# Transposing the normalised input of each batch group through memory and VectorE instead of TensorE

## The diff under test

x0 of groups 2 to 7 (those that the loop passes prepare) is no longer turned over by PE. SP writes x0 of group g + 1 to a scratch tensor x0_rows in memory (two DMAs of 256 KB), waits until they have landed, and reads it back in four DMAs, one for each block of 32 features, so that in tile x0q each block of 32 nodes by 32 features lies on the right partitions and columns, but is itself not yet turned. Each run of bytes in these reads is 32 floats, 128 bytes. DVE then turns the 32 by 32 blocks with its block transpose, one instruction for each batch (128x512), behind items 9 and 14, into tile x0t. High and low parts are taken from x0t in SBUF instead of a PSUM bank. PE's wait for the low parts moves from before node product 2 to the first GT products of the next pass. Groups 0 and 1 are turned over by PE as before.

```diff
--- before.py
+++ after.py
@@ -42,7 +42,7 @@
 RING = 6
 
 
-def build(nc, x, adj, alpha, w, d, fc_w, fc_b, router_w, w1, b1, w2, b2, comb_rows, out):
+def build(nc, x, adj, alpha, w, d, fc_w, fc_b, router_w, w1, b1, w2, b2, comb_rows, x0_rows, out):
     B, N, D = x.shape
     E = router_w.shape[0]
     NT = N // P
@@ -91,6 +91,8 @@
         xg = sb("xg", [P, NT, GB, D])
         x0 = sb("x0", [P, NT, GB, D])
         x0s = sb("x0s", [P, 2, NT, GB, D], F32R)
+        x0q = sb("x0q", [P, GB, N])
+        x0t = sb("x0t", [P, GB, N])
         GT = sb("GT", [P, GB, BABY, 2, N], F32R)
         y1s = GT[:, 1].rearrange("p i s n -> p (i s n)")[:, 0:2 * T * D] \
             .rearrange("p (s t b c) -> p s t b c", s=2, t=NT, b=GB)
@@ -171,6 +173,7 @@
         x0_ready = sem("x0_ready")
         x0_hi, x0_lo = sem("x0_hi"), sem("x0_lo")
         x0t_mm, x0t_hi, x0t_lo = sem("x0t_mm"), sem("x0t_hi"), sem("x0t_lo")
+        x0_kept, x0q_in, x0_turned = sem("x0_kept"), sem("x0q_in"), sem("x0_turned")
         gt_mm, gt_hi, gt_lo = sem("gt_mm"), sem("gt_hi"), sem("gt_lo")
         q_mm, q_ready = sem("q_mm"), sem("q_ready")
         y2_hi, y2_lo = sem("y2_hi"), sem("y2_lo")
@@ -212,6 +215,7 @@
         REP_ITEMS = [0, 2, 6, 8, 14]
         REP_BANK, REP_PE = [3, 7], 6
         Z_SCALE, Z_ITEM = 4, 10
+        X0_TURN = [9, 14]
         UP_BANK, SUM_BANK = [4, 5, 6], [0, 1]
         X0_BANK, X0_SETUP = [0, 5], [6, 7]
         CREP_BANK, FR_BANK, V2_BANK = [1, 2, 3], [2, 0, 7], 2
@@ -282,7 +286,22 @@
                 src = comb_rows[bass.ds(h, 1), b, e:e + count, :].rearrange("o e n -> (o e) n").partition_broadcast(P)
                 sp.dma_start(dst, src).then_inc(rep_in[k], 16)
 
-            def expert_weights(h, g=None):
+            def keep_x0(g):
+
+                sp.wait_ge(x0_ready, g + 1)
+                for b in range(GB):
+                    sp.dma_start(x0_rows[b].rearrange("(t p) c -> p t c", p=P), x0[:, :, b, :]).then_inc(x0_kept, 16)
+
+            def blocks_of_x0(g):
+
+                sp.wait_ge(x0_kept, 32 * (g - 1))
+                sp.wait_ge(x0t_lo, GB * g)
+                blocks = x0_rows.rearrange("b (i q) (j a) -> j q (b i) a", q=32, a=32)
+                for j in range(4):
+                    sp.dma_start(x0q[32 * j:32 * (j + 1), :, :].rearrange("p b (i a) -> p (b i) a", a=32),
+                                 blocks[j]).then_inc(x0q_in, 16)
+
+            def expert_weights(h, g=None, more=False):
 
                 sp.wait_ge(ct_copied, h + 1)
                 for b in range(GB):
@@ -296,8 +315,12 @@
                 if g is not None:
                     replicate(h, 0, 2, 0, 0)
                     replicate(h, 1, 4, 0, 2)
+                    if more:
+                        keep_x0(g + 1)
                     sp.wait_ge(y1_add, NT * g + NT)
                 replicate(h, 2, 2, 0, 6)
+                if more:
+                    blocks_of_x0(g + 1)
                 if g is not None:
                     sp.wait_ge(h8_mm, NT * g + NT)
                 replicate(h, 3, 6, 1, 0)
@@ -309,11 +332,11 @@
             sp.dma_start(w12_raw[:, 1], w2.rearrange("e f c -> f e c")).then_inc(w12_in, 16)
             next_x(2)
             with sp.Fori(1, GROUPS - 2) as g:
-                expert_weights(g - 1, g)
+                expert_weights(g - 1, g, True)
                 next_x(g + 2)
                 store(g - 1)
             for g in range(GROUPS - 2, GROUPS):
-                expert_weights(g - 1, g)
+                expert_weights(g - 1, g, g < GROUPS - 1)
                 store(g - 1)
             expert_weights(GROUPS - 1)
             store(GROUPS - 1)
@@ -392,6 +415,12 @@
                 for b in range(GB):
                     act.wait_ge(x0t_mm, GB * g + b + 1)
                     high(GT[:, b, 0, 0, :], bank[banks[b]][:, :]).then_inc(x0t_hi, 1)
+
+            def high_turned(g):
+
+                for b in range(GB):
+                    act.wait_ge(x0_turned, GB * (g - 2) + b + 1)
+                    high(GT[:, b, 0, 0, :], x0t[:, b, :]).then_inc(x0t_hi, 1)
 
             def high_gt(g, k, turn):
 
@@ -489,7 +518,7 @@
                         high_z(g, 1)
                 item_high(h, ITEMS - 1)
                 if more:
-                    high_x0t(g + 1)
+                    high_turned(g + 1)
                 elif g is not None:
                     route_tanh(g)
                 copy_sum(h, 1)
@@ -608,6 +637,16 @@
             def low_x0t(g, b, banks=X0_BANK):
                 dve.wait_ge(x0t_hi, GB * g + b + 1)
                 low(GT[:, b, 0, 1, :], bank[banks[b]][:, :], GT[:, b, 0, 0, :]).then_inc(x0t_lo, 1)
+
+            def turn_x0(g, b):
+                if b == 0:
+                    dve.wait_ge(x0q_in, 64 * (g - 1))
+                    dve.wait_ge(x0t_lo, GB * g)
+                v.transpose(x0t[:, b, :], x0q[:, b, :]).then_inc(x0_turned, 1)
+
+            def low_turned(g, b):
+                dve.wait_ge(x0t_hi, GB * g + b + 1)
+                low(GT[:, b, 0, 1, :], x0t[:, b, :], GT[:, b, 0, 0, :]).then_inc(x0t_lo, 1)
 
             def low_gt(g, k, turn):
                 dve.wait_ge(gt_hi, 2 * GB * g + turn + 1)
@@ -852,6 +891,8 @@
                         ln_var(1, g)
                     if Z_SCALE <= i < Z_SCALE + 4 and g is not None:
                         scale_z(g, (i - Z_SCALE) // 2, (i - Z_SCALE) % 2)
+                    if i in X0_TURN and more:
+                        turn_x0(g + 1, X0_TURN.index(i))
                     if i in (Z_ITEM + 1, Z_ITEM + 2) and g is not None:
                         low_z(g, i - Z_ITEM - 1)
                 item_low(h, ITEMS - 1)
@@ -860,7 +901,7 @@
                     route_start(g)
                 if more:
                     for b in range(GB):
-                        low_x0t(g + 1, b)
+                        low_turned(g + 1, b)
                     route_on(g, 0)
                     low_gt(g + 1, 0, 0)
                 elif g is not None:
@@ -1145,12 +1186,6 @@
                             replicate(h, s)
                         if e == LAG - 1:
                             pe.matmul(bank[SUM_BANK[b]][:, :], b2s[:, b, :], combT[:, :], start=True, stop=False)
-                    if s == ITEMS and more:
-                        pe.wait_ge(x0_ready, g + 2)
-                        transpose_x0(0)
-                    if s == ITEMS + 1 and more:
-                        pe.wait_ge(gelu_done, ITEMS * h + ITEMS - 2)
-                        transpose_x0(1)
                     i = s - LAG
                     if i >= 0:
                         b, e = i // E, i % E
@@ -1170,7 +1205,6 @@
                 transpose_out(h, 1)
                 if more:
                     nodes_product(1)
-                    pe.wait_ge(x0t_lo, GB * g + 2 * GB)
                     nodes_product(2)
 
             def iteration(g, first=False, final=False):
@@ -1184,6 +1218,7 @@
                     b, t = q_tile(i)
                     if i in (0, 2):
                         pe.wait_ge(gt_lo, 2 * GB * g + (2 * GB if first else 2 * b + 2))
+                        pe.wait_ge(x0t_lo, GB * g + b + 1)
                     if i >= 4:
                         pe.wait_ge(q_ready, T * g + i - 3)
                     dst = bank[GT_BANK[i % 4]][:, 0:BABY * D]
@@ -1238,7 +1273,7 @@
     from concourse import mybir as _mybir
     from concourse.bass_utils import run_bass_kernel_spmd as _run
 
-    nc = _bacc.Bacc("TRN2", target_bir_lowering=False, num_devices=1)
+    nc = _bacc.Bacc("TRN2", target_bir_lowering=False, num_devices=1, dynamic_dma_scratch_size=4096)
     arrays, args = {}, []
     for name in _INS:
         a = _np.ascontiguousarray(inputs[name])
@@ -1247,6 +1282,7 @@
     shape = arrays["in_x_dram"].shape
     E, (B, N) = inputs["L0_ffn_router_w"].shape[0], shape[0:2]
     args.append(nc.dram_tensor("comb_rows", (B // 2, 2, E, N), _mybir.dt.float32, kind="Internal").ap())
+    args.append(nc.dram_tensor("x0_rows", (2, N, shape[2]), _mybir.dt.float32, kind="Internal").ap())
     args.append(nc.dram_tensor("out_0_dram", shape, _mybir.dt.float32, kind="ExternalOutput").ap())
     build(nc, *args)
     r = _run(nc, [arrays], core_ids=[0])
```

## What the kernel has to compute

```python
x = x + gnn(_layernorm(x), adj, alpha_train, w, d, fc_in_w, fc_in_b)
x = x + moe(_layernorm(x), router_w, w1, b1, w2, b2)

def gnn(x, ...):                       # x0 = x, the normalised input
    h = einsum('bnd,ed->bne', x, fc_in_w) + fc_in_b
    w_eff = w * clip(d, 0, 1) @ w.T
    for _ in range(8):                 # dt = 1/8
        ax = einsum('nm,bmd->bnd', adj, h)
        h = h + dt * (sigmoid(alpha) * 0.5 * (ax - h) + h @ w_eff - h + x0)
    return h

def moe(tokens, ...):                  # top 2 of 8 experts by softmax(router), weights made to sum to 1
    for e in range(8):
        y = gelu(tokens @ w1[e] + b1[e]) @ w2[e] + b2[e]
        out = out + combine[:, e:e+1] * y
```

## Baseline

| | us |
|---|---|
| median of 3 runs | 561.58 (561.27 to 563.02) |
| profiled execution | 561.54 |
| its span, first to last instruction | 559.7 |
| PE busy in the span | 546.2 (98%) |
| DVE busy | 433.3 (77%) |
| ACT busy | 307.2 (55%) |
| DMA queue of SP, share of 16 engines | 23.1% |

### One profiled run, no edit

How to read it: one execution, slowest core, us unless ns; L and a number is a source line. 1 busy time by engine, 2 the same in 40 slices (tenths; PEclk the granted TensorE clock), 3 DMA queues, 4 the chain that set the end, 5 groups by cost and what they waited for, 6 DMA issues and landing times.

```text
span 559.7 us, 9276 instructions
## 1 busy us (share of the span) xinstructions
PE 546.2 (98%) x3023; PEld 474.7 (85%) x3023; DVE 433.3 (77%) x1113; ACT 307.2 (55%) x533; POOL 53.5 (10%) x42
## 2 busy tenths in 40 slices
PE   5999999999999999999999999999999999999797
PEld 4778988988899788988899788987899788987585
DVE  6989687689667986689667995689667994489695
ACT  6313433578354863568354873578354872258484
POOL 1102011110110101110110101110110101010100
PEclk9999999999999999999999999999999999999899
DMA  3120010370104400370105500270104400260141
GB/s 125 44 70 1 0 40 1 116 225 1 37 2 178 159 19 19 104 236 0 37 2 164 173 19 19 81 251 8 38 2 155 145 19 21 70 233 1 41 188 39
DMA packets 25759, 43.15 MB, mean 77 GB/s; under 512 B 1462, under 2 KB 20236, under 8 KB 23820
## 3 DMA queue, kind: packets, MB, share of 16 engines
q1 hardware_dynamic: 25740, 42.91, 23.1%
HBM read 38.45 MB, written 4.46 MB: 77 GB/s over the span
## 4 chain that ended last, share of the span: by engine, by line
PE 90%; DVE 5%; issue 1%; ACT 1%; DMA 1%; POOL 0%; SPq 0%
PE bank L967 28%; PE bank L969 27%; PE bank L968 27%; PE bank L1092 2%; DVE scs L544 2%; PE bank L986 1%; PE bank L1112 1%; DVE work L836 1%; PE bank L1106 1%; DMA work<-in_adj_dram 1%; PE bank L995 1%; PE bank L1147 1%; PE bank L1121 1%; PE bank L1099 1%; DVE x L573 0%
## 5 line engine op out<-in xcount | busy, mean ns | idle before, releaser
L478 ACT ACTIVATE work<-bank,cols 128x512 f32<-128x512 f32 x128 | 87.1, 680 | 18.2 <-PE bank L969 18.1
L367 ACT ACTIVATE scs<-work 128x512 fp32r<-128x512 f32 x132 | 83.3, 632 | 25.0 <-DVE work L836 24.1
L544 DVE TENSOR_TENSOR scs<-work,scs 128x512 fp32r<-128x512 f32 x132 | 89.8, 681 | 1.9 <-ACT scs L367 0.5
L967 PE MATMUL bank<-M,GT 128*128 128x384 f32 x192 | 65.7, 342 | 0.0
L969 PE MATMUL bank<-M,GT 128*128 128x384 f32 x192 | 65.0, 339 | 0.0
L968 PE MATMUL bank<-M,GT 128*128 128x384 f32 x192 | 65.0, 338 | 0.0
L836 DVE TENSOR_TENSOR work<-work,GT 128x512 f32<-128x512 f32 x90 | 60.8, 681 | 2.6 <-ACT work L478 2.1
L544 DVE TENSOR_TENSOR GT<-bank,GT 128x512 fp32r<-128x512 f32 x48 | 32.3, 688 | 37.8 <-ACT GT L367 37.5
L367 ACT ACTIVATE GT<-bank 128x512 fp32r<-128x512 f32 x48 | 27.5, 593 | 61.5 <-PE bank L969 59.1
L893 DVE TENSOR_TENSOR Q<-bank,bias 128x384 f32<-128x384 f32 x64 | 35.6, 557 | 32.8 <-PE bank L969 31.9
L337 POOL TENSOR_TENSOR rstd<-ve,nhalf 128x8 f32<-128x8 f32 x16 | 30.6, 1910 | 292.5 <-DVE ve L564 292.5
(11 more groups left out here) (182 smaller groups left out, 1267.8 us busy)
## 6 DMA issues: line engine op xcount, KB each, us to landing
GT<-comb_rows SPq DMA_DIRECT2D x8, 1536.0 KB, 7.1
Q<-comb_rows SPq DMA_DIRECT2D x16, 512.0 KB, 6.1
GT<-comb_rows SPq DMA_DIRECT2D x7, 1024.0 KB, 6.3
xn<-in_x_dram SPq DMA_DIRECT2D x16, 256.0 KB, 7.5
out_dram<-outs SPq DMA_DIRECT2D x16, 256.0 KB, 2.3
GT<-comb_rows SPq DMA_DIRECT2D x7, 512.0 KB, 4.3
work<-in_adj_dram SPq DMA_DIRECT2D x4, 256.0 KB, 3.3
work<-in_L_ffn_w_dram SPq DMA_DIRECT2D x2, 512.0 KB, 6.3
```

The costliest lines, as they stand in the source:

```text
L367: return nc.scalar.activation(dst, src, ACT.Copy)
L478: nc.scalar.activation(hid[:, i % 2, :], bank[UP_BANK[i % 3]][:, :], ACT.Gelu, bias=cols[:, B1_COL + e:B1_COL + e + 1]).then_inc(gelu_done, 1)
L544: return v.tensor_tensor(dst, src, hi.bitcast(FP32), ALU.subtract)
L967: pe.matmul(dst, wh, xh, start=start, stop=False)
```

## On the chip

The edit cost 1.2% of the run time.

The changed kernel takes 569.54 us, median of 6 runs (565.38 to 571.08), against 562.11 us (560.5 to 563.55, 6 runs) of the kernel before on the same chip: ratio 1.0118, interval 1.0075 to 1.0161. Run again on another occasion it gave 1.0133 [1.011, 1.0156] (last experiment). It is slower, by 7.4 us where +1.2 was forecast. The time lies just inside the range (559.0 to 570.0), but the forecast's own case (within 0.3%) did not come, and none of the rivals names what happened.

The account below looks back on a forecast made before the run. PE was taken to bound the loop, with DVE nearly level. Six passes, each 2 x 0.62 us of DVE transposes less 1.04 us in hand, add 1.2 us to 561.54: 562.7, put at 562.8; range 559.0 to 570.0.

Parts of the forecast that it names:

- the forecast's own case: Whole kernel: DVE transposes at 0.62 us pitch add 0.20 us a pass, 562.8 us, within 0.3% of before; chance 0.50.
- rival 4: Expert stage: DVE has hidden slack, so the whole 0.95 us a pass stays saved, 555.8 us; chance 0.08.
- VectorE's sum: End of expert stage: a pass changes by 2 x pitch - 1.04 us; at pitch 0.62 that is +0.20.
- the rivals at 0.34 and 0.67 to 1.13: DVE transpose pitch: 0.34 gives 559.4 us, chance 0.08; 0.67 to 1.13 gives 563.4 to 568.9 us, chance 0.17.
- Both waits of PE: PE waits for DVE's low parts: about 0.6 us before the logits, and once before the last down products.
- the 0.3 us that were left: Item 8's weights: the margin by which the added DMA work stays hidden if short packets cost 29 ns.
- I take 7.5 us, the nearest row: Four x0 loads, 4096 packets of 128 B: priced at 29 ns a packet like 512 B packets, 7.5 us.
- that wait lies ahead of the other and is no further cost, since the last down product is bound by DVE anyway: Before the logits: PE starts them 0.62 us late, said to add nothing to the pass.
- rival 2: DVE transpose slower: pitch 0.67 to 0.8 gives 563.4 to 564.9 us, 1.13 gives 568.9; chance 0.17.
- rival 1: DMA loads: 128 B packets above 30.5 ns make DVE wait at item 8, 577 to 606 us; chance 0.17.

Follow-up runs that it names:

- last experiment: The changed kernel unaltered, measured again beside two other versions on the same chip: 568.26 us, ratio 1.0133 to the kernel before.
- turns behind items 13 and 14: Changed kernel with DVE's two block transposes moved from behind items 9 and 14 to behind items 13 and 14: 562.08 us, ratio 1.0003.
- shorter packets: Against the version with turns behind items 13 and 14: x0 blocks read in eight DMAs of 64-byte runs, not four of 128-byte runs; 562.3 us, ratio 1.0008.
- filled wait: Changed kernel plus two unused 128x512 matmuls on PE ahead of its wait for z's low part, before the logits: 562.24 us, ratio 1.0007.
- later logits: Changed kernel with the logits moved behind the next down product, item 11's, nothing added: 561.5 us, ratio 1.0007.
- both kinds of transposes: Kernel before, PE's transposes kept, plus two unused DVE block transposes of constants behind items 9 and 14, no x0 DMA: 571.18 us, ratio 1.0176.
- more on DVE: Against the version with turns behind items 13 and 14: an unused 512-element reduction on DVE ahead of each block transpose; 569.43 us, ratio 1.0145.

## Review

### Why the prediction failed, step by step

**Right: what goes.** PE's transposes were put at 0.95 us a pass. Without anything in their place a pass is 62.50 us, 0.85 less, and the kernel takes 0.992 of before's time; rival 4's 555.8 us would have been nearly right for a kernel whose DVE had the room.

**Right: VectorE's sum.** The pitch was taken as 0.62 and is 0.62 and 0.63; the rivals at 0.34 and 0.67 to 1.13 are out. A pass should change by +0.20 and changes by +0.16 wherever the clock stays (63.51 for 63.35). Both waits of PE stand where they were put. (One reading was short: in pass 2 of before PE's weight loads wait for DVE at a third place too, 0.45 us at 190.95; the sum does not use it.) Four versions keep the transposes in the bound stage and have no falls in their profiled loops: turns behind items 13 and 14, the same with shorter packets, filled wait, later logits. They measure 1.0003 to 1.0008 of before, which is the forecast's case, within 0.3%; the forecast +0.2% lies inside their intervals. The Trainium skill, page "Vector Engine (DVE) Microarchitecture Reference", section "3.8 The reshape front-end and per-opcode configuration", has the transposing mode at one element per cycle per lane; the trace agrees, with 0.62 us beside the 0.60 of plain 512-element work.

**Right in the result, too dear in its price: the DMA work.** It was hidden, by more than the 0.3 us that were left. The queue's share grew from 23.1% of 559.7 x 16 = 2069 us, summed over the 16 engines, to 29.1% of 568.9 x 16 = 2649; less 6 x 1024 writes at 26 ns (160), 420 us are left for 24576 packets of 128 B: an estimate of 17 ns each, not 29, and with the 195 us of the shorter runs 12.5 ns for 64 B. The step that was mis-sized is "I take 7.5 us, the nearest row": four loads cost 4.4 us by this price, and item 8's weights land 4.3 us ahead of their use (by the median landing time; the forecast had 0.3). The Trainium skill, page "DMA: Bandwidth & Descriptors", section "Specifications", has transfers under 512 B read, modified and written; these reads of 128 and 64 B from memory show no such price here, and the measurement decides.

**Wrong: the wait ahead of the logits.** The step that failed is "that wait lies ahead of the other and is no further cost, since the last down product is bound by DVE anyway". As time it was right: pass 1 holds both waits and takes 63.51. What it left out is that the stretch behind the wait need not run at the same rate. PE idles 0.62 us where it idled 0.21, then runs 1.95 us of narrow matmuls, and after that, in three or four of the six passes, the clock stands at its lower level for some 3 us. Seven matmuls take 0.43 us in place of 0.23 and two lie between, 1.6 us in all (with both kinds of transposes, where PE has no wait to spend, the whole of it is seen: 65.54 - 63.94). PE's wait at the last down products, 0.49 us in pass 1, can take up that much of it; 1.14 us reach the pass. Four falls make 4.6 us of the profiled run, beside the 1.0 that six times 0.16 makes. The prediction read the clock as a constant of the loop (1.00 in the earlier trace rows) and so had no rival in which PE's own rate changes. That the time still lies in the range is luck: the range was drawn up to 570.0 for the slow transpose of rival 2 (568.9) and the first lateness of rival 1, and neither came.

**Shown and open.** Shown: the wait at that place brings the falls. Taken away by order (turns behind items 13 and 14, later logits) or covered by filler, the falls in the loop go; put into the kernel before, they come; full-width work behind the wait doesn't help. The falls come without the DMA and with PE's transposes in place, and DVE's load in the stage does not bring them. Open: which passes are hit (four of six here, three in the second profile, none in the first pass of either, though its wait is as long), and why a wait before the last down products, though longer, brings almost none (one fall in 24 passes: turns behind items 13 and 14, shorter packets, later logits, more on DVE). The difference that the runs point to is that the narrow logits follow the one wait and precede the other, but no run had the wait at that place without the logits, so this is argued, not shown.

### What to carry to other kernels

When work goes from a full engine to a second one that is nearly full, look for the next stage on that second engine with a wait in it: the same two instructions cost 7 us with one of them ahead of z's low parts, nothing with both behind them, and left a gain of 4.6 us behind the items, where DVE waited for ACT anyway. A wait on TensorE that is covered as time can still cost its clock, so read the granted clock of short windows around every new wait, above all next to narrow matmuls. And where the change can be had by order alone, first deliver what TensorE waits for, then do the extra work.

### What the runs showed of the hardware that was not expected

- A wait of 0.62 us ahead of the logits (0.21 before) was followed by the clock's lower level in three to four of six passes, though PE is busy 63.0 of 63.5 us in a pass without a fall. A fall lasts some 3 us and costs 1.14 us of a pass. The Trainium skill, page "TensorE: Matmul & The Clock Gate", section "A second HAM failure mode: psum-queue depth-cycling", tells of a kernel in which TensorE's short idle times between groups of matmuls come often enough to send the clock to and fro between its levels; the trace agrees that a short idle time can do it, with 0.62 us, but how often it must come no run here shows.
- The reverse, in the version with more on DVE: with two waits of 0.58 and 1.86 us between full-width down products PE was busy for 2.42 of 4 us and the granted clock stayed at 1.00 in five of six passes.
- A 32 by 32 block transpose of 128x512 f32 on VectorE costs nearly what a plain instruction on as many elements costs: 0.62 us from start to start, beside 0.60.
- Reads from memory in runs of 128 and 64 B cost some 17 and 12.5 ns a packet on one of 16 DMA engines, estimates from the queue's share, where 512 B loads showed 29.
